# The final loads, sums and stores of a scan-and-experts kernel in four pieces of four token tiles instead of eight of two

## The diff under test

The 16 token tiles are dealt out in four pieces of four tiles, instead of eight of two. PE and ACT take pieces 0 and 2, DVE takes 1 and 3. Loads of `back` and stores of the output go by the same pieces, so each moves twice as much and there are half as many. In PSUM, each piece's linear layer now has one bank for itself; before, a bank held the two tiles of a PE piece and the two of a DVE piece.

```diff
-    PIECES = [(j, j + 2) for j in range(0, 16, 2)]
-    PE_PIECES = (0, 2, 4, 6)
-    DVE_PIECES = (1, 3, 5, 7)
-    PW = 2
+    PIECES = [(j, j + TC) for j in range(0, NT, TC)]
+    PE_PIECES = (0, 2)
+    DVE_PIECES = (1, 3)
+    PW = TC
...
                 act.wait_ge(s_sum, m + 1)
                 nc.scalar.copy(acc[:, start:end, :].rearrange("p j d -> p (j d)"),
-                               bank(LD[m], PW * P)).then_inc(s_acc[n], 1)
+                               bank(LD[n])).then_inc(s_acc[n], 1)
...
-                dve.wait_ge(s_ld_ps, c + 1)
+                dve.wait_ge(s_ld_ps, n + 1)
                 a = acc[:, start:end, :].rearrange("p j d -> p (j d)")
-                nc.vector.tensor_tensor(a, a, ps[:, LD[c], PW * P:2 * PW * P], ALU.add).then_inc(s_ld_added, 1)
+                nc.vector.tensor_tensor(a, a, bank(LD[n]), ALU.add).then_inc(s_ld_added, 1)
...
-            for c, n in enumerate(PE_PIECES):
-                start, end = PIECES[n]
-                mm(bank(LD[c]), one_row[:], ldb[0:1, :].unsqueeze(1).to_broadcast([1, TC, P]), start=True, stop=False,
+            for n, (start, end) in enumerate(PIECES):
+                mm(bank(LD[n]), one_row[:], ldb[0:1, :].unsqueeze(1).to_broadcast([1, PW, P]), start=True, stop=False,
                    skip_group_check=True)
-                mm(ps[:, LD[c], 0:PW * P], ident[:], acc[:, start:end, :].rearrange("p j d -> p (j d)"),
-                   start=False, stop=False, skip_group_check=True)
-                for i in range(TC):
-                    j = c * TC + i
-                    last = mm(ps[:, LD[c], i * P:(i + 1) * P], xg_t[:, j * P:(j + 1) * P], watt[:, W_LD, :],
-                              start=False, stop=(i >= PW), skip_group_check=True)
+                if n in PE_PIECES:
+                    mm(bank(LD[n]), ident[:], acc[:, start:end, :].rearrange("p j d -> p (j d)"),
+                       start=False, stop=False, skip_group_check=True)
+                for j in range(start, end):
+                    last = mm(ps[:, LD[n], (j - start) * P:(j - start + 1) * P], xg_t[:, j * P:(j + 1) * P],
+                              watt[:, W_LD, :], start=False, stop=(n in DVE_PIECES), skip_group_check=True)
...
                 pe.wait_ge(s_diag, m + 1)
-                pe.wait_ge(s_ld_added, m + 1)
                 pe.wait_ge(s_res[n], 16)
                 for j in range(start, end):
-                    to = ps[:, LD[m], (j - start) * P:(j - start + 1) * P]
+                    to = ps[:, LD[n], (j - start) * P:(j - start + 1) * P]
```

## The computation

```python
xn = _layernorm(x, axis=-1)
# recurrent layer
x = (x_fwd + x_bwd) / 2 + identity        # two gated linear scans
x = jax.nn.gelu(x) @ ld_W + ld_b + identity
# experts: two of 16 for each token
gathered = out_padded[jnp.minimum(slot, sentinel - 1)]
gathered = jnp.where(valid[:, None], gathered, jnp.zeros((), xf.dtype))
out = (gathered * weights.reshape(-1)[:, None]).reshape(T, K, d).sum(axis=1)
# together
x = x + recurrent(xn) + experts(xn)
```

## Baseline

| | before |
|---|---|
| median of 3 runs | 138.37 us (137.61 to 139.69) |
| the profiled execution's own time | 139.54 us |
| span of the profiled execution | 137.7 us |
| PE busy in the span | 117.7 us (85%) |
| DVE / ACT / POOL busy | 76.1 / 59.5 / 75.4 us |
| granted TensorE clock, mean | 0.986 |
| busy in the last 13.7 us (from 124.0 us): PE / DVE / ACT | 10.19 / 4.83 / 1.49 us |
| 128.0 to 134.0 us: moved by the DMA engines | 336 to 408 GB/s |

### Profiler output for the unedited kernel

The page is one execution under the profiler, slowest core; times in us unless marked ns, Lnnn a source line. Parts: engine busy times, 40 slices in busy tenths (PEclk is TensorE's granted clock), DMA queues, the critical chain, the costliest instruction groups (busy, mean ns, idle before and its releaser), DMA issues.

```text
span 137.7 us, 1965 instructions
## 1 busy us (share of the span) xinstructions
PE 117.7 (85%) x581; PEld 74.5 (54%) x581; DVE 76.1 (55%) x224; ACT 59.5 (43%) x104; POOL 75.4 (55%) x93
## 2 busy tenths in 40 slices
PE   0949899979989946664999999989969999999981
PEld 0237683533434311111688987969758777654570
DVE  4597766796899599982642633516061505110282
ACT  4037798976576945916123042140404294000031
POOL 6111137777777777830005877777777777780000
PEclk9999999999999999999599999999999999999999
DMA  3899994741211111117323827558464111112994
GB/s 111 245 397 289 321 413 159 163 164 60 62 50 46 58 48 48 58 37 185 103 94 108 255 80 253 193 158 250 139 193 135 48 57 43 36 45 60 343 360 155
DMA packets 17207, 20.73 MB, mean 151 GB/s; under 512 B 2318, under 2 KB 12688, under 8 KB 17200
## 3 DMA queue, kind: packets, MB, share of 16 engines
q1 hardware_dynamic: 9248, 10.41, 24.5%
q10 hardware_dynamic: 5648, 6.03, 14.0%
q0 software_dynamic: 2304, 4.21, 9.2%
HBM read 10.65 MB, written 10.52 MB: 154 GB/s over the span
## 4 chain that ended last, share of the span: by engine, by line
POOL 26%; issue 24%; DMA 17%; PE 17%; DVE 10%; POOLq 2%; ACTq 1%; ACT 0%; DVEq 0%; SPq 0%
POOL slot_rows L337 16%; POOL choice_rows L352 10%; PE ps L901 6%; DMA choice_rows<-ye,tags 6%; PE ps L913 6%; DMA back<-choice_rows 5%; DMA x<-x_d 3%; DMA xe<-slot_rows 2%; DMA slot_rows<-rows,slot 2%; PE ps L777 1%; DVE ye L713 1%; PE ps L787 1%; DVE stats L556 1%; PE ps L891 1%; DVE rows L568 1%
## 5 line engine op out<-in xcount | busy, mean ns | idle before, releaser
L352 POOL DMA_INDIRECT choice_rows<-ye,tags x40 | 39.1, 977 | 25.0 <-DVE ye L714 14.6
L337 POOL DMA_INDIRECT slot_rows<-rows,slot x32 | 31.5, 985 | 12.6 <-issue 12.6
L489 ACT ACTIVATE hid<-ps 128x640 f32<-128x640 f32 x16 | 11.3, 703 | 34.4 <-PE ps L901 34.4
L913 PE MATMUL ps<-w,hid 128*128 128x128 f32 x192 | 22.7, 275 | 0.0
L913 PEld LDWEIGHTS ps<-w,hid 128*128 128x128 f32 x192 | 22.1, 192 | 0.2 <-issue 0.2
L901 PE MATMUL ps<-xe_t,w 128*128 128x320 f32 x64 | 20.4, 465 | 2.0 <-DVE xe_t L703 1.1
L813 PE MATMUL ps<-ones 128*128 128x512 bf16 x50 | 14.5, 438 | 3.2 <-POOL ones L313 3.2
L901 PEld LDWEIGHTS ps<-xe_t,w 128*128 128x128 f32 x64 | 12.5, 206 | 6.9 <-issue 2.4
L806 PE MATMUL ps<-proj,watt 128*128 128x512 f32 x32 | 14.7, 603 | 1.2 <-DVE gate_x L655 1.1
L718 DVE COPY tags<-xe 128x5 int32<-128x5 int32 x8 | 1.5, 193 | 20.4 <-SPq L267 20.4
L806 PEld LDWEIGHTS ps<-proj,watt 128*128 128x128 f32 x32 | 5.5, 189 | 9.6 <-issue 7.0
(11 more groups left out here) (99 smaller groups left out, 167.5 us busy)
## 6 DMA issues: line engine op xcount, KB each, us to landing
w<-w_d ACTq DMA_DIRECT2D x16, 256.0 KB, 3.5
slot_rows<-empty_rows SPq DMA_DIRECT2D x1, 2580.0 KB, 13.8
xe<-slot_rows SPq DMA_DIRECT2D x7, 322.5 KB, 3.7
choice_rows<-zeros SPq DMA_DIRECT2D x1, 2048.0 KB, 15.1
back<-choice_rows SPq DMA_DIRECT2D x4, 256.0 KB, 5.4
back<-choice_rows ACTq DMA_DIRECT2D x4, 256.0 KB, 5.9
x<-x_d SPq DMA_DIRECT2D x3, 256.0 KB, 5.2
choice_rows<-ye,tags POOLq DMA_INDIRECT x40
```

The lines of the kernel that those rows point to most:

```text
L337: pool.indirect_dma_start(slot_rows, bass.IndirectOffsetOnAxis(slot[:, k, j:j + 1], 0), rows[:, j, k, :], None, bounds_check=NSLOT - 1, oo ...
L352: pool.indirect_dma_start(choice_rows, bass.IndirectOffsetOnAxis(tags[:, r, n:n + 1], 0), ye[:, r, n, :], None, bounds_check=last_id, oob_ ...
L489: nc.scalar.activation(hid[:, o, :, o * HALF:o * HALF + CAP], ps[:, HID[o]:HID[o] + FB, 0:CAP], ACT.Gelu).then_inc(s_gelu, 1)
L913: last = mm(ps[:, RES[o], n * P:(n + 1) * P], hid[:, o, b, n * P:(n + 1) * P], w2[:, r, o, b, :], start=(b == 0), stop=(b == FB - 1))
```

## On the chip

Slower: a run takes 1.6% more time than it did.

| | before | after |
|---|---|---|
| median, four executions each | 138.23 us (137.61 to 139.69) | 140.07 us (139.7 to 141.09) |
| ratio of after to before | | 1.016, 95% interval 1.0085 to 1.0235 |
| the profiled execution's own time | 139.54 us | 139.70 us |
| its span | 137.7 us | 137.9 us |
| first issue of a load of `back` | 125.35 us | 124.71 us |

The kernel became slower, by 1.84 us in the medians. The ratio in the table leaves slow executions out, which takes one of the four before (139.69 us) away, and so it stands above 1.013, the ratio of the two medians. The two spans differ by only 0.2 us, because the profiled execution after reached its first load 0.64 us earlier. The stretch in which the change acts has to be counted from that issue, and it grew by 0.84 us (13.19 - 12.35).

A forecast was written before the change was run, and what follows sets the result against it. The prediction took the closing pipeline of loads, sums and stores as the bound: PE and ACT's later end +1.4, larger last store +0.3, undisturbed loads -0.4, so +1.3 us on 138.37, forecast 139.6 us, range 138.3 to 140.8 us.

The forecast's parts named there:

- What bounds it: the tail pipeline, not the linear layer: Last ten microseconds: loads, sums and stores are where the change acts; linear layer's additions lie ahead, under GpSimd's scatter wait.
- The sums start 1.5 us later: First load of each queue, twice as large: sums start at about 131.3 us, 1.5 us later.
- DVE ends 0.9 us later: DVE's sums at the end: four times two tiles, 4.9 us, ending near 136.2 us instead of 135.3, +0.9 us.
- PE and ACT set the end, 1.4 us later: Second PE piece: lands near 133.6 us, products 2.30 us, copy 0.66 us; ends near 136.5 instead of 135.1, +1.4 us.
- The last store takes 0.3 us more: Last output store, twice as large: an estimated +0.3 us on its 2.3 us.
- Loads without stores beside them give back 0.4 us: Loads of `back`: no early stores compete with them, worth perhaps -0.4 us.
- The sum of 1.3 us: Whole kernel: 1.4 + 0.3 - 0.4 = +1.3 us on 138.37 us.

## Looking back

### Why the prediction was right

**The main cause.** The change makes the pipeline of load, sum and store at the end coarser, and leaves more work behind the last load. Counted from the first issue of a load, the kernel ended after 12.35 and 12.31 us before the change, and after 13.19 and 13.34 us with it: 0.84 to 1.03 us more (a third trace of the changed kernel, with a fall of the clock in it, had 13.78 us). Behind the last load for PE now stand 16 products (2.02 us) and a copy of 512 columns (0.59 us), where 8 products (1.13 us) and a copy of 0.37 us stood. Between the trace of the kernel before that ends on PE and ACT (12.31 us) and the first of the changed kernel (13.19 us), the last products start 0.47 us earlier (8.11 to 7.64 us after the first issue), products and copy up to the last store take 1.11 us more (1.57 to 2.68 us), and from that store's issue to the end it is 0.24 us more (2.63 to 2.87 us): 0.88 us in all. With the loads alone put back to two tiles the kernel took 138.83 us, and the kernel before with its loads alone made twice as large 139.33 us, beside 139.89 us for the changed kernel and 138.45 us for the kernel before on the same chip. Made a second time, into two pieces of eight tiles, the change cost 5.8 us over the kernel before (144.31 against 138.5 us), of which about 1.4 us is a fall of the clock amid the last products.

The linear layer ahead of the loads has no part in it: from the first products of the experts' second matrix, at about 70 us, to the first issue of a load it took 55.15 to 55.25 us in all eight traces, with the linear layer as before and as changed.

The forecast was 139.6 us, slower by 0.9%, in a range of 138.3 to 140.8 us. Measured were 140.07 us and ratios of 1.016, 1.0111 and 1.0058 in three comparisons, all slower and all within 2% in their ratio, though the interval of the first reaches 1.0235. Point by point:

- **What bounds it: the tail pipeline, not the linear layer.** Right. With the linear layer as changed and loads of two tiles, only 0.3% of loss was left, and its interval (0.9993 to 1.0065) includes no loss at all.
- **The sums start 1.5 us later.** The direction was right and the size too large. Counted from the first issue of a load, PE's sums moved from 4.32 to 5.25 us, 0.93 us. The forecast took the time at which a second pair of small loads lands and set it at 131.3 us, by spreading the arrivals evenly up to the third load. PE loaded its first weights for the second piece at 130.81 us already, 5.46 us after the first issue, and the first store was issued only at 131.15 us. Nor did this step set the end: in another trace of the kernel before, PE's sums began at 5.00 us and the end came at 12.31 us.
- **DVE ends 0.9 us later.** Too large: 0.18 us (9.91 to 10.09 us), or 0.50 us against another trace of the kernel before, where DVE ended at 9.59 us. DVE's waits between pieces went away, and four sums in a row took 1.14 us where two took 0.61 us.
- **PE and ACT set the end, 1.4 us later.** They do set it after the change, but their own end moved by 0.58 us (the last copy ended at 9.71 us before and at 10.29 us after). The 16 products took 2.02 us and not 2.30 us, a span that held two groups of 8 and the gap between them, and the second load came 0.6 us earlier than the forecast had it (7.64 us after the first issue in place of 8.25 us, 133.6 - 125.35). The forecast also counted from PE's and ACT's own end, 135.1 us, though it had just put the end of the last sums, on DVE, at 135.3 us; counted from there its 1.4 us would be 1.2 us.
- **The last store takes 0.3 us more.** Right in size: in the trace of the kernel before that ends on PE and ACT, 2.63 us went from the issue of ACT's last store to the end of the span (133.57 to 136.2), and 2.87 us in two traces of the changed kernel (135.03 to 137.9 in the first); a third had 2.46 us. For this the Trainium skill, in "DMA: Bandwidth & Descriptors", section "Anatomy of one DMA — SWDGE (gpsimd) path", gives a fixed 2.0 us and bytes over 436 GB/s; from 128 to 256 KB that is an estimated 0.3 us, and the traces agree with 0.24 us but for the third, though these stores come from the hardware queues.
- **Loads without stores beside them give back 0.4 us.** Right in size: PE's last load was there for the products at 7.64 us (132.35 - 124.71) in place of 8.17 us (133.52 - 125.35), 0.5 us earlier. It is part of the 0.58 us above. That the missing stores did it is not shown: with large loads and small stores the last products started at 7.52 us, and with small loads and large stores at least the last 8 of them waited for a load until 7.85 us, against 8.17 us before, so the size of the loads may have the larger part in it.

So the term that was mis-sized is the one of PE and ACT: 1.4 us less the 0.4 us given back is 1.0 us, where 0.58 us was measured. The sum of 1.3 us stands against 0.84 to 1.03 us in the traces and 0.97, 1.44 and 1.84 us in the medians.

That 139.6 us lies so near the 140.07 us measured is in part luck: the forecast rise was too large by 0.3 to 0.5 us against the traces, and the first comparison showed about 0.9 us that the stretch of the change does not explain.

**Where the rest of the 1.84 us lies, and what stays open.** Between the two traces of the kernel before, the first issue of a load moved by 1.46 us, and by 1.37 us of it the two were apart at 70 us already, ahead of all that the change touches. So, as far as the traces show, the rest of the 1.84 us is scatter of that early part. The executions other than the first four of the kernel before have a mean granted clock on record. Sorted by it, the median of the changed kernel is higher by about 0.9 us (0.99 and more), 0.8 us (0.98 to 0.99), 1.1 us (0.965 to 0.98) and 1.4 us (below 0.965), from 1, 5, 12 and 5 of its executions, which is near the 0.84 to 1.03 us of the traces. What differs besides is the mix: of 58 executions of the kernel before 18 had a mean clock of 0.99 or more, with a median of 137.97 us, and of 23 of the changed kernel only one. Whether the change has a part in that mix is open; with the changed kernel's loads alone put back to two tiles it was 3 of 12. One of three traces of the changed kernel also had a fall of the clock at 118 to 122 us that made its stretch 13.78 us; none of the two traces of the kernel before had one there, too few to say whether the change brings it.

### What to carry to other kernels

At the end of a kernel, read the time from the landing of the last load to the last store, not the number of transfers. In this kernel fewer and larger pieces saved nothing, and each doubling put twice the sums behind the last load and left the DMA engines idle between loads and stores, for 1 us with pieces of four tiles and for at least 4 us with pieces of eight. Count such a stage from its first issue rather than from the start of the span, since here, in the kernel before, that stretch repeated within 0.04 us while its start wandered by 1.46 us.

### What the runs showed of the hardware

The granted clock fell at different places in executions of the same kernel. In the first trace of the kernel before it was 0.60 in the mean from 65 to 68 us; in the second it was 1.00 from 60 to 72 us. The same eight products stand there in both, behind a wait of 0.94 and 0.93 us:

```profile
65.67 4.05 PE L901 MATMUL ps<-xe_t,w 128*128 128x320 f32 x8 [0.94 <-DVE xe_t L726]
65.94 2.42 PE L901 MATMUL ps<-xe_t,w 128*128 128x320 f32 x8 [0.93 <-DVE xe_t L726]
```

They took 4.05 and 2.42 us, 1.63 us apart, and the two spans were 137.7 and 136.2 us. The clock also fell with PE busy all the time, to 0.50 from 120 to 122 us in the second trace of the changed kernel; PE had been busy without a pause from 108 us on. And with pieces of eight tiles it fell only after the products had begun, behind a wait of 3.38 us, and 32 products took 5.44 us where two groups of 16 had taken 2.02 us each.

The Trainium skill, "TensorE: Matmul & The Clock Gate", in "Part 1: The HAM clock gate", describes a gate whose default is the throttled state and which activity releases. The wait of 3.38 us ahead of the fall agrees with that. The fall at 118 to 122 us with PE busy is not explained by idling, and at 65 us waits as long as each other were followed by a fall in one trace and by none in the other.

Sums on DVE in groups of four took 0.285 us each (1.14 us for four) and in groups of two 0.305 us.
